# A third score bank for both attention layers of a fused two-layer transformer kernel, with the rows of maxima transposed beside a score

**Profile.** The page is one execution under the profiler, slowest core; times in us unless marked ns, Lnnn a source line. Parts: engine busy times, 40 slices in busy tenths (PEclk is TensorE's granted clock), DMA queues, the critical chain, the costliest instruction groups (busy, mean ns, idle before and its releaser), DMA issues.

```text
span 1226.4 us, 20153 instructions
## 1 busy us (share of the span) xinstructions
PE 1130.3 (92%) x5846; PEld 644.6 (53%) x5846; DVE 862.7 (70%) x2715; ACT 941.2 (77%) x2639; POOL 364.0 (30%) x460
## 2 busy tenths in 40 slices
PE   5989998999989999899989999899998999989998
PEld 3536753376434764357543675347643575435743
DVE  5735867678765878569676687767876597856844
ACT  3985898858986789867997589876898578986751
POOL 1024314432234223252233421442232432323310
PEclk9999999999999999999999999999999999999999
DMA  5311232022210233003320123202231033300220
GB/s 192 72 69 48 50 108 64 5 61 69 83 53 4 71 87 98 11 3 79 106 71 11 47 51 106 64 5 62 78 88 38 4 79 89 87 3 26 56 71 9
DMA packets 43647, 72.75 MB, mean 59 GB/s; under 512 B 9664, under 2 KB 25408, under 8 KB 43216
## 3 DMA queue, kind: packets, MB, share of 16 engines
q1 hardware_dynamic: 42142, 66.95, 20.3%
q10 hardware_dynamic: 1394, 4.50, 1.4%
HBM read 45.34 MB, written 8.80 MB: 44 GB/s over the span
## 4 chain that ended last, share of the span: by engine, by line
PE 64%; ACT 15%; DVE 12%; issue 5%; DMA 2%; POOL 1%; SPq 1%; ACTq 0%; DVEq 0%; POOLq 0%
PE ps_m L698 15%; PE ps_o L678 10%; ACT masked L919 7%; ACT pt L970 6%; PE ps_max L587 5%; PE ps_exp L587 4%; DVE masked L1310 4%; PE ps_m L496 3%; PE ps_exp L589 3%; PE ps_exp L496 3%; PE ps_m L498 3%; PE ps_m L497 3%; PE ps_exp L498 2%; PE ps_max L814 2%; PE ps_exp L497 2%
## 5 line engine op out<-in xcount | busy, mean ns | idle before, releaser
L1310 DVE CUSTOM_DVE_ANT_0 masked<-ps_max,mask 128x512 f32<-128x512 f32 (+3 forms) x768 | 350.1, 487 | 169.5 <-PE ps_max L587 101.2
L919 ACT ACTIVATE masked<-masked,low 128x512 f32<-128x512 f32 (+3 forms) x768 | 423.1, 554 | 52.4 <-DVE low L1310 50.8
L1177 POOL TENSOR_SCALAR_AFFINE_SELECT pt<-pt 128x512 f32<-128x512 f32 (+2 forms) x192 | 143.6, 748 | 556.1 <-ACT pt L970 556.1
L970 ACT ACTIVATE pt<-ps_exp 128x384 f32<-128x384 f32 (+1 forms) x480 | 237.4, 517 | 75.7 <-PE ps_exp L587 48.3
L678 PE MATMUL ps_o<-pt,val 128*32 128x128 f32 (+6 forms) x1536 | 178.7, 445 | 6.8 <-POOL pt L1177 6.8
L698 PE MATMUL ps_m<-at,oe_sb 128*128 128x512 f32 x300 | 154.3, 601 | 1.9 <-DVE at L1361 1.8
L919 ACT ACTIVATION_READ_ACCUMULATOR masked<-masked,low 128x1 f32 x768 | 147.2, 192 | 0.0
L587 PE MATMUL ps_max<-s2k,s1q 72*128 72x512 bf16 (+3 forms) x512 | 121.7, 304 | 21.3 <-DVE low L1310 14.0
L1361 DVE TENSOR_TENSOR at<-osb,hots 128x512 f32<-128x512 f32 x150 | 103.2, 689 | 29.8 <-PE ps_m L698 29.8
L587 PE MATMUL ps_exp<-s1q,s2k 75*128 75x384 bf16 (+3 forms) x384 | 90.7, 304 | 30.8 <-ACT pt L970 30.5
L678 PEld LDWEIGHTS ps_o<-pt,val 128*32 128x32 f32 (+1 forms) x1536 | 51.7, 117 | 106.8 <-issue 75.2
(11 more groups left out here) (188 smaller groups left out, 2019.4 us busy)
## 6 DMA issues: line engine op xcount, KB each, us to landing
hots<-hot_d SPq DMA_DIRECT2D x48, 256.0 KB, 4.8
s1q<-parts_q SPq DMA_DIRECT2D x96, 96.0 KB
s2k<-parts_k SPq DMA_DIRECT2D x93, 96.0 KB
s1q<-pt SPq DMA_DIRECT2D x64, 128.0 KB, 2.3
s1k<-pt SPq DMA_DIRECT2D x64, 128.0 KB, 2.3
hots<-hot_d ACTq DMA_DIRECT2D x16, 256.0 KB, 4.8
parts_q<-pt SPq DMA_DIRECT2D x24, 128.0 KB, 2.3
parts_k<-pt SPq DMA_DIRECT2D x24, 128.0 KB, 3.9
```

Source lines behind the costliest of these rows:

```text
L919: last = nc.scalar.activation(e, e, ACT.Exp, bias=low[:, g % 2, c:c + 1], scale=-1.0, accum_out=den[:, g % 2, c:c + 1])
L970: nc.scalar.activation(pt[:, (n % 2) * 4 + j, 0:c1 - c0], score_bank(k, u)[:, c0:c1], ACT.Exp).then_inc(exp_done[k].sem, 1)
L1177: nc.gpsimd.affine_select(out=v, in_=v, compare_op=ALU.is_ge, fill=0.0, base=0, pattern=[[0, HG[k]], [0, m], [1, P]], channel_multiplier=- ...
L1310: last = v.tensor_tensor_reduce(out=masked[:, u % JUNK, c0:c0 + w], in0=src[:, c0:c0 + w], in1=mask[:, S - w:S], scale=-1.0, scalar=POS, o ...
```

**Timings so far.**

| | us |
|---|---|
| median of 3 runs | 1226.84 (1225.18 to 1228.56) |
| the profiled execution | 1228.14 |
| its span in the trace | 1226.4 |
| PE busy | 1130.3 (92%) |
| ACT busy | 941.2 (77%) |
| DVE busy | 862.7 (70%) |
| POOL busy | 364.0 (30%) |

**Computes.**

```python
x = L0_attn_x                                # (8, 512, 128)
x = x + attn(layernorm(x))                   # layer A, 16 heads of 8, values 32 wide
x = x + ffn(layernorm(x))                    # layer F, 8 heads of 64

def attn(x):
    Q, K = heads(x), heads(x @ Wk + bk)
    V = heads(x @ Wv + bv)
    scores = Q @ K.T + causal_mask           # 512 x 512 for each head
    o = softmax(scores) @ V
    return x + gelu(merge(o)) @ Wf + bf

def ffn(x):
    q, k = heads(x @ w_q), heads(x @ w_k)
    gates = sigmoid(x @ w_gate)              # 8 experts for each head and token
    gm = one_hot(argmax(gates)) * gates
    values = einsum('bhne,ehdk,bnd->bhnk', gm, value_experts, x)
    out = softmax(q * SCALE @ k.T + causal_mask) @ values
    return einsum('bhne,ehkd,bhnk->bhnd', gm, output_experts, out).sum(heads)
```

**Change tried.** Score units of both layers go round three banks: `ps_exp0`, `ps_exp1` and `ps_m0`. From unit 24 of layer A on, five banks are used. A score unit thus waits for the exponential of the unit three (then five) before it. `ps_m0` had taken the transposed rows of maxima. These rows now go to columns 384 to 512 of the bank of a score unit of the group's second stage, which itself writes columns 0 to 384; the transposition stands ahead of that unit (the third of layer A's stage, the second of layer F's), where before it came behind the stage's first, and ScalarE copies the rows ahead of that unit's exponential. The first group's rows of layer A go to `ps_exp0`. Three instead of two of layer A's scores are issued ahead of the last two max units, and three instead of two of the next layer A's max units ahead of layer F's last product with the values. The tables that place the values, the sums and the products among the units are moved by up to four units.

```diff
+SCORE_BANKS = {"A": 3, "F": 3}
+BANK["A", "T", 0] = 2
-SCORES_AT = 10
+SCORES_AT, SCORES_FIRST = 10, 3
+BESIDE = ('A', 'F')
+ROWS_WITH = {"A": 2, "F": 1}
-VALUE_AT = {2: 0, 3: 1, 5: 2, 7: 3}
+AHEAD = 3
+VALUE_AT = {3: 0, 4: 1, 6: 2, 8: 3}
-STEPS_AT += [("A", u) for u in (1, 2, 4, 7, 11, 15, 19, 23, 27, 31)]
+STEPS_AT += [("A", u) for u in (1, 3, 5, 7, 10, 13, 16, 19, 23, 27)]
-PRODUCTS_AT = {35: T * E - TURN - 1, 39: T * E - TURN}
-LAST_AT = {(36 + n if n else 33): T * E - TURN + n for n in range(TURN)}
+PRODUCTS_AT = {31: T * E - TURN - 1, 39: T * E - TURN}
+LAST_AT = {(35 + n if n else 31): T * E - TURN + n for n in range(TURN)}
-SUMS_AT = 8
+SUMS_AT = 10
...
         def score_bank(k, u):
-            return (ps_exp + ps_max)[u % 4] if k == "A" and u >= WIDE else ps_exp[u % 2]
+            if k == "A" and u >= WIDE:
+                return (ps_exp + ps_max + ps_m[0:1])[(u - WIDE) % 5]
+            return (ps_exp + ps_m[0:1])[u % 3]
+        def rows_unit(k, g):
+            return ((g - 1) * STAGES + 1) * HG[k] + ROWS_WITH[k]
+        def transposed_at(k, g):
+            if g == 0 or k not in BESIDE:
+                return ps_m[BANK[(k, "T", g)]], 0
+            return score_bank(k, rows_unit(k, g)), 384
...
             def maxima_transposed(k, b, g):
-                dst = free(k, "T", g, (t_done[k], b, g + 1))
+                if g == 0 or k not in BESIDE:
+                    if k == "A" and exp_done["F"].count(b - 1, UNITS["F"] - 2):
+                        pe.wait_ge(exp_done["F"].sem, exp_done["F"].count(b - 1, UNITS["F"] - 2))
+                    free(k, "T", g, (t_done[k], b, g + 1))
+                else:
+                    score_bank_free(k, b, rows_unit(k, g))
+                dst, c = transposed_at(k, g)
...
+            def score_bank_free(k, b, u):
                 if k == "A" and u in (WIDE + 2, WIDE + 3):
                     pe.wait_ge(max_done["A"].sem, max_done["A"].count(b, UNITS["A"]))
-                elif u >= 2:
-                    pe.wait_ge(exp_done[k].sem, exp_done[k].count(b, u - 3 if k == "A" and u >= WIDE + 4 else u - 1))
+                elif k == "A" and u >= WIDE + 4:
+                    pe.wait_ge(exp_done[k].sem, exp_done[k].count(b, u - 4))
+                elif u >= SCORE_BANKS[k]:
+                    pe.wait_ge(exp_done[k].sem, exp_done[k].count(b, u + 1 - SCORE_BANKS[k]))
                 elif k == "A":
                     pe.wait_ge(va.sem, va.count(b, T))
                 else:
-                    pe.wait_ge(chosen.sem, chosen.count(b, choices(T * E - 1 + u)))
+                    pe.wait_ge(chosen.sem, chosen.count(b, choices(min(T * E - 1 + u, T * E))))
...
                         for j in range(HG["A"]):
                             u = n * HG["A"] + j
-                            if u >= 2:
+                            if s == 1 and j == ROWS_WITH["A"] and g + 1 < GROUPS:
+                                maxima_transposed("A", a, g + 1)
+                            if u >= SCORES_FIRST:
                                 score_unit("A", a, g, s, j)
...
-                            if s == 1 and j == 0 and g + 1 < GROUPS:
-                                maxima_transposed("A", a, g + 1)
...
             def maxima(k, b, g):
-                act.wait_ge(t_ready[k].sem, t_ready[k].count(b, g + 1))
-                src = ps_m[BANK[(k, "T", g)]]
+                if g == 0 or k not in BESIDE:
+                    act.wait_ge(t_ready[k].sem, t_ready[k].count(b, g + 1))
+                else:
+                    act.wait_ge(s_ready[k].sem, s_ready[k].count(b, rows_unit(k, g) + 1))
+                src, c = transposed_at(k, g)
```

More of the change, by code:

```diff
@@ L622, in maxima_transposed @@
             def maxima_transposed(k, b, g):
-                dst = free(k, "T", g, (t_done[k], b, g + 1))
+                if g == 0 or k not in BESIDE:
[5 more added lines that the diff above has]
+                dst, c = transposed_at(k, g)
                 pe.wait_ge(neg_ready[k].sem, neg_ready[k].count(b, g + 1))
                 if k == "A":
-                    nc.tensor.transpose(dst[:].bitcast(BF16)[0:48, 0:P], nm_a[:, g % 2, :], ident_b[:]
+                    nc.tensor.transpose(dst[:].bitcast(BF16)[0:48, 2 * c:2 * c + P], nm_a[:, g % 2, :], ident_b[:]
                                         ).then_inc(t_ready[k].sem, 1)
                 else:
-                    nc.tensor.transpose(dst[0:16, 0:P], nm_f[:, g % 2, :], ident_sb[:]).then_inc(t_ready[k].sem, 1)
-            def score_unit(k, b, g, s, j):
-                u, h = (g * STAGES + s) * HG[k] + j, g * HG[k] + j
+                    nc.tensor.transpose(dst[0:16, c:c + P], nm_f[:, g % 2, :], ident_sb[:]).then_inc(t_ready[k].sem, 1)
+            def score_bank_free(k, b, u):
                 if k == "A" and u in (WIDE + 2, WIDE + 3):
                     pe.wait_ge(max_done["A"].sem, max_done["A"].count(b, UNITS["A"]))
-                elif u >= 2:
-                    pe.wait_ge(exp_done[k].sem, exp_done[k].count(b, u - 3 if k == "A" and u >= WIDE + 4 else u - 1))
+                elif k == "A" and u >= WIDE + 4:
+                    pe.wait_ge(exp_done[k].sem, exp_done[k].count(b, u - 4))
+                elif u >= SCORE_BANKS[k]:
+                    pe.wait_ge(exp_done[k].sem, exp_done[k].count(b, u + 1 - SCORE_BANKS[k]))
                 elif k == "A":
@@ L640, in score_unit @@
                 else:
-                    pe.wait_ge(chosen.sem, chosen.count(b, choices(T * E - 1 + u)))
+                    pe.wait_ge(chosen.sem, chosen.count(b, choices(min(T * E - 1 + u, T * E))))
+            def score_unit(k, b, g, s, j):
+                u, h = (g * STAGES + s) * HG[k] + j, g * HG[k] + j
+                score_bank_free(k, b, u)
                 dst = score_bank(k, u)
@@ L721, in attention_a @@
                 for n, (g, m) in enumerate(pre_units(a)):
-                    if a > 0 and n < 2:
+                    if a > 0 and n < AHEAD:
                         continue
@@ L729, in attention_a @@
                         rows_arrived(a, 0)
-                        score_unit("A", a, 0, 0, 0)
-                        score_unit("A", a, 0, 0, 1)
+                        for j in range(SCORES_FIRST):
+                            score_unit("A", a, 0, 0, j)
                     max_unit("A", a, g, m)
@@ L773, in attention_f @@
                             u = n * HG["F"] + j
+                            if s == 1 and j == ROWS_WITH["F"] and g + 1 < GROUPS:
+                                maxima_transposed("F", f, g + 1)
                             score_unit("F", f, g, s, j)
@@ L787, in attention_f @@
                                     maxima_transposed("A", f + 1, 0)
-                            if s == 1 and j == 0 and g + 1 < GROUPS:
-                                maxima_transposed("F", f, g + 1)
                         if n == 1:
@@ L794, in attention_f @@
                 if f + 1 < B:
-                    value_a(f + 1, 0)
-                    for g, m in pre_units(f + 1)[:2]:
+                    for n, (g, m) in enumerate(pre_units(f + 1)[:AHEAD]):
+                        if n == 2:
+                            value_a(f + 1, 0)
                         if m == 0:
@@ L891, in maxima @@
                 if k == "A":
-                    copy(mt_a[:, g % 2, :], src[:].bitcast(BF16)[0:48, 0:P]).then_inc(t_done[k].sem, 1)
+                    copy(mt_a[:, g % 2, :], src[:].bitcast(BF16)[0:48, 2 * c:2 * c + P]).then_inc(t_done[k].sem, 1)
                 else:
-                    copy(mt_f[:, g % 2, :], src[0:16, 0:P]).then_inc(t_done[k].sem, 1)
+                    copy(mt_f[:, g % 2, :], src[0:16, c:c + P]).then_inc(t_done[k].sem, 1)
             def repeat_hots(f, p):
@@ L976, in attention @@
                     if g == 2 and m == SCORES_AT:
-                        weights(k, b, 0, 0)
-                        weights(k, b, 0, 1)
+                        for j in range(SCORES_FIRST):
+                            weights(k, b, 0, j)
                     denominators(k, b, g, m)
@@ L998, in attention @@
                             u, m = n * HG[k] + j, s * HG[k] + j
-                            if k == "F" or u >= 2:
+                            if s == 1 and j == ROWS_WITH[k] and g + 1 < GROUPS:
+                                maxima(k, b, g + 1)
+                            if k == "F" or u >= SCORES_FIRST:
                                 weights(k, b, n, j)
-                            if k == "F" and s == 1 and j == 0 and g + 1 < GROUPS:
-                                maxima(k, b, g + 1)
                             if k == "A":
@@ L1014, in attention @@
                                 firsts(b + 1, u - 1)
-                            if k == "A" and s == 1 and j == 0 and g + 1 < GROUPS:
-                                maxima(k, b, g + 1)
                             if k == "F":
```

**Effect.** The kernel needs nearly the same time, 0.42% less.

| | before | after |
|---|---|---|
| median of 20 runs, us | 1227.47 | 1221.88 |
| lowest and highest | 1225.18 to 1229.29 | 1218.95 to 1227.06 |
| span of the profiled execution | 1226.4 | 1221.1 |
| PE busy | 1130.3 | 1128.3 |
| TensorE's mean granted clock | 0.996 | 0.985 |

The ratio is 0.9958, with a 95% interval of 0.9948 to 0.9968: 0.42% faster, where 1% was forecast.

What follows compares the result with a forecast made beforehand. ScalarE's 2.5 us idle in 12 us of layer A's scores bounded the gain there, 1.6 us open on TensorE in layer F; 12 + 1.6 - 2, about 12 us off 1226.8, gave 1215 us, range 1203 to 1225 us.

Steps and rivals of the forecast that it cites:

- A third bank gives about 1.5 us for each sequence in layer A, 12 us in all: Layer A's scores: one more score issued early keeps ScalarE fed, gaining 1.5 us for each sequence, 12 us in all.
- In layer F the third bank brings 0.2 us for each sequence: Layer F's scores: TensorE is busy 41.47 of 43.10 us, so the gain is 0.2 us a sequence, 1.6 us in all.
- The rows leave a unit or two later and land after they are wanted: Rival at 48 group starts: late rows of maxima cost 0.4 us each, 19 us, giving 1234 us; chance of slower 0.07.
- TensorE's waits for GpSimd's select grow by 2 us: Products with the values: TensorE comes earlier, so its 6.8 us of waits for GpSimd's select may grow by some 2 us.

**Why the prediction was wrong in size.**

**The main cause.** The change is two changes. Layer A's third score bank, with the tables moved for it, makes the kernel 3.1% faster: with layer F put back to two banks the kernel took 1189.3 us against 1226.6. Layer F's third bank, with its rows of maxima transposed and sent a unit later, gives 32.6 us of that back, and 1221.9 us is what is left. The forecast was 12 us gained in layer A and 1.6 us in layer F. That the time came within 7 us of the forecast is luck: both terms missed by over 20 us, in opposite directions.

**"A third bank gives about 1.5 us for each sequence in layer A, 12 us in all": mis-sized.** It measured 4.24 us, 33.9 us in all. The mechanism was right: TensorE's wait for exponentials in front of layer A's scores fell from 30.5 to 4.6 us, and with the old depth of look-ahead put back on the changed tables layer A's stretch, from its first score to the projection, returned from 39.45 to 44.00 us (in the last sequence, where the clock stayed up, from 39.65 to 42.34, so that part of the gain comes with the moved tables). The bound was drawn too narrowly: it was ScalarE's idle time in 12 us of the score stretch, 2.5 us. Over the whole stretch from the first layer A score to the projection, ScalarE was busy for 37.31 of 43.59 us before and for 37.06 of 40.04 us after, so its idle time fell from 6.3 to 3.0 us in that sequence. Of the gain in a later sequence, 3.2 us had been made by the time of the seventh of twelve causal selects, and the rest came behind it.

**"In layer F the third bank brings 0.2 us for each sequence": this is the step that failed.** It cost 3.93 us for each of seven sequences, of which (21.9 - 1.4) / 7 = 2.9 us are a new wait for the rows of maxima. I looked only at how full TensorE was there, and not at what a TensorE further ahead would ask for, or at what else was being sent at that moment. Two things met at layer F's second group:

- Contention. The second of two 4 KB row transfers was issued behind the first of two 256 KB copies of the expert choices. The score that reads the rows started 5.38 us after the first row transfer was issued, where before it had started after 3.09 us without any wait. With those copies cut to 32 KB from the second sequence on, from the same queue at the same moments, it started after 3.13 us, and the kernel took 1199.4 us.
- Lateness. The rows go a unit later while TensorE comes sooner: it wanted them 2.0 us after the first issue. With the copies sent two units later 0.7 us of wait was left there, and with small copies 1.3 us. Sent a unit earlier the rows cost no wait at all, but TensorE then stood 30.2 us before the negated maxima, 4.7 us before the change (1203.6 us).

The kernel with the small copies still took 10 us more than the one with layer F on two banks. 2.5 us of that are its first sequence, whose copies kept their full size: its layer F stretch took 55.51 us against 53.05. In the six sequences behind it the stretch was 1.3 us longer, as much as the wait that was left. Of those 1.3 us 0.7 are lateness by the run with the copies sent later; whether the rest comes from the small copies isn't shown.

**"The rows leave a unit or two later and land after they are wanted": the danger was named, and given too little weight.** It was told as the way to a slower kernel, 0.4 us at each of 48 group starts or 19 us. It came as 21.9 us at eight starts, 2.7 us each, with the clock's price on top. Layer A's 24 starts show almost none of it. The 1.77 us that the prediction took for the transfer's time is the time in which SyncE issued three transfers of layer A's rows, and so not how long TensorE must wait for them: for layer F's rows 2.71 us passed from the first issue to the score even with the large copies away. The kernel ended faster only because layer A's gain was nearly three times as large as forecast.

**"TensorE's waits for GpSimd's select grow by 2 us": they did not.** They were 6.8 us before and are 6.8 us after.

**The clock.** The long waits cost more than themselves. Here are two sequences of the changed kernel, from layer F's first score to the next layer A's, with the same wait of 3.02 us for the rows (columns: stretch, us, busy us of PE, PEld, DVE, ACT and POOL, granted clock, DMA share, GB/s):

```profile
287.84:344.53 56.69, 50.73 (x244) 28.29 (x245) 40.29 (x156) 48.66 (x157) 17.32 (x22) 0.97 0.34 95
865.01:922.68 57.67, 52.04 (x244) 29.31 (x245) 40.41 (x156) 48.67 (x157) 17.49 (x22) 0.94 0.34 93
```

At a mean clock of 0.97 about 3.4 us of the stretch ran at the lower level (0.03 x 2 x 56.69), and at 0.94 about 6.9 us. Those 3.5 us more at 1.2 GHz made the stretch 0.98 us longer. With the rows transposed a unit earlier, two layer F stretches with the same waits took 55.11 us at a mean clock of 0.97 and 53.48 us at 1.00: there about 3.3 us at the lower level cost 1.6 us. TensorE's first score behind the wait shows it as well: 0.77 us, where 0.47 us stands at full clock. Before the change the clock was 1.00 in this stretch; what the whole span's mean of 0.996 lacks lies at its start and end (26.3 to 33.1 us, 0.50).

**What to carry to other kernels.**

What a buffer more in a ping-pong can win is bounded by the idle time of the partners over the whole stretch that they share, and not only in the slices that look worst: here 4.9 us of TensorE's and 6.3 us of ScalarE's, of which 4.2 were won. An engine that runs further ahead also asks sooner for everything that it needs from others: list the next thing that it waits for, how long that takes to arrive, and which large transfers are sent within a few microseconds of it. When a change does the same thing in two stages, time each stage by itself: here one was worth 37 us and the other cost 33.

**What the runs showed of the hardware.**

- A 4 KB transfer issued among two 256 KB copies from another engine's queue kept its reader waiting until 5.38 us after the first issue; among two 32 KB copies it was 3.13 us. The small transfer was not served ahead of the large ones.
- One unit's shift of a copy in the kernel before, 1226.6 to 1234.9 us, was enough to bring the collision about.
- In each of the first seven sequences of the changed kernel TensorE's clock fell to its lower level between 0.9 us before and 1.5 us behind the end of a wait of 2.3 to 3.4 us; the mean clock of the span fell from 0.996 to 0.985. Shorter waits do not rule it out: with the rows transposed a unit earlier the longest of three waits in layer F was 1.8 us, and behind it the clock fell in six of the first seven sequences and stayed up in the fifth, with the same waits.
- The Trainium skill's page "TensorE: Matmul & The Clock Gate", section "What's actually happening", states that the array's clock has just two levels, 1.2 and 2.4 GHz, and that the lower one follows idleness. The trace agrees on the levels: every spell below full clock is recorded at 0.50 of it. Each fall in the changed kernel's first seven sequences came with a wait, too, but the fifth sequence above shows that such waits do not always bring one.
